# Other hold lengths in the plan of the three side PSUM banks of a two-layer transformer kernel

## The chip, the cores and the metric

The kernel runs on one core of a Trainium2 chip. The metric is the time of one execution on the device in microseconds (us). The core has five engines with a queue each: TensorE (PE, with its weight loads shown apart as PEld), VectorE (DVE), ScalarE (ACT), GpSimd (POOL) and SyncE (SP), which here only issues transfers. They meet through semaphores. TensorE writes its results into PSUM, which has 8 banks of 128 x 512 float32.

## The reference

Two transformer layers follow each other on x of 2 x 1024 x 288, in float32. Each layer has 16 heads of 18 columns and a hidden layer of 1152. Layer 0 is, cut short:

```
ada = silu(c) @ W_ada + b_ada            # six rows of 288: shift, scale, gate, twice
h = layernorm(x) * (1 + scale_msa) + shift_msa
q, k, v = split(h @ W_qkv + b_qkv)
attn = softmax(q * D**-0.5 @ k.T)        # per head, 1024 x 1024
x = x + gate_msa * ((attn @ v) @ W_proj + b_proj)
h = layernorm(x) * (1 + scale_mlp) + shift_mlp
x = x + gate_mlp * (gelu(h @ W_fc1 + b_fc1) @ W_fc2 + b_fc2)
```

Layer 1 has the same form, but its attention is over the 16 heads at each position (nthd,ntkd->nthk). The kernel computes it in small cells; the change does not touch it.

## The kernel before

**Stages.** Conditioning, norms and the queries and keys of the first pairs come first. Then the attention loop of layer 0 runs (method `attention` of each engine), from about 57 to 470 us. The MLP of layer 0, the attention of layer 1 and its MLP follow.

**Pairs and slots.** The loop takes two heads together, which makes 16 pairs over the two batch rows (NPAIR). A pair needs 8 slots (SLOTS), one for each block of 128 keys; pair p has slots 8p to 8p + 7. In each slot ScalarE takes two exponents of 128 x 1024 (L1478), over scores that TensorE has computed (L1743), and TensorE adds the weighted values (L1755). The softmax subtracts a maximum for each row. It is computed ahead: TensorE computes the scores once more in another orientation (L1716) and VectorE reduces each 128 x 512 result to a row maximum (L968). Four of these stand in each slot, called S, and they are for the pair 12 slots later (S_LEAD). After a pair's last maximum VectorE reduces them once more (neg_max, L975), POOL scales and splits them, TensorE turns them (M, L1723) three slots ahead of the pair, ScalarE copies them out of PSUM (L1467), and SP moves them into the pair's stack (L584).

**Pieces and stacks.** Queries and keys come in pieces of up to 126 rows (P, L1707, seven matmuls). Each has two halves, one 24 and one 20 slots ahead of the first pair that uses it. From slot 0 on, pieces are computed in slots 0, 4, 16, 20, 32, 36, 40, 44, 48, 52, 64, 68, 80, 84, 96 and 100. ScalarE copies them (L1458), POOL splits them into two float16 parts (L751, L753), and SP copies 12 groups of rows into the stack of each pair (L578), one transfer after another. POOL also splits one job of weights in each of the pairs 1 to 9 (L710 to L716), between its share of the maxima and the next piece. SP issues the load of a job behind the stacks of pair p + 2.

**Results.** At a pair's end ScalarE copies its sums (L1487), TensorE turns them (O, L1731) in slot 8p + 9, and VectorE divides by the sum of the exponents (L985, L989), behind the four reductions of that slot.

**Banks.** Banks 2 to 5 hold the scores, bank 6 the weighted sum. Everything else, S, P, M and O, shares banks 0, 1 and 7 (SIDE_BANKS). Which of them a step takes is worked out when the program is built, by `plan_banks`. It walks through the steps in TensorE's order and keeps for each bank a time until which it is taken, in slots. A step takes the bank that is free first and keeps it for HOLD of its kind. In the running kernel these lengths are nothing but the choice of bank: before each step TensorE waits until the bank's user before it has been read (`side`, `project`, `freed`). For S that is its reduction, for P its copy by ScalarE, for M the copy of the maxima, for O the division. V and A are steps ahead of the scores.

**Order.** TensorE's order within a slot is written out by hand: the weighted sum of the slot before (W), the first two matmuls of a piece (P0), S0, S1, O or M or V, the rest of the piece (P1 to P3), the scores of the next slot's first half (A), S2, the scores of its second half (B), S3. A waits for the first exponent of the present slot and B for the second, since the scores take their banks. ScalarE's order in a slot is its two exponents (in the first slot of a pair with the copy of the sums between them), then a copy of a piece, then that of the maxima.

Of the kernel before, what the change touches and what calls it, by code (L numbers as in the profile page):

```python
# [12 lines left out]
P = 128  # L13
# [34 lines left out]
def hidden_blocks_kernel(nc, x, cond, qkv_w, qkv_b, proj_w, proj_b, fc1_w, fc1_b, fc2_w, fc2_b,  # L48
                         ada_w, ada_b, identity, ones_rows, lo_rows, max_rows, zeros, out):
    gelus = [ACT.Gelu_apprx_tanh, ACT.Gelu]  # L50
    with ExitStack() as ctx:
# [341 lines left out]
        MLP_AT = {6: 0, 8: 1, 10: 2, 12: 3}  # L393
        S_LEAD, M_LEAD, P_LEADS, O_LAG = 12, 3, (24, 20), SLOTS + 1
        ALL_SLOTS = range(SLOTS - P_LEADS[0], NPAIR * SLOTS)
        HOLD = {"S": 0.45, "P": 1.3, "M": 1.2, "O": 2.0, "V": 0.6, "A": 1.0}
        EARLY_BANKS, SIDE_BANKS = (0, 1, 7, 2, 3, 4, 5, 6), (0, 1, 7)
        SCORES_FIRST = -1
        PE_ORDER = ['W', 'P0', 'S0', 'S1', 'O', 'P1', 'P2', 'P3', 'A', 'S2', 'B', 'S3']
# [38 lines left out]
        def plan_banks():  # L438
# [5 lines left out]
            for s in ALL_SLOTS:  # L444
                maxima, others = maxima_of(s), other_of(s)
                order = [x for k in PE_ORDER for x in (part_of(s) if k == 'P0' else maxima[int(k[1]):int(k[1]) + 1] if k[0] == 'S' else others if k == 'O' else [])]
                for i, step in enumerate(order):
                    now = s + i / 6
                    b = min(EARLY_BANKS if s < SCORES_FIRST - 1 else SIDE_BANKS if s < TAIL_FROM else (7,), key=lambda k: (max(at[k], now), at[k]))
                    bank_of[step], user_before[step] = b, last[b]  # L450
                    at[b], last[b] = max(at[b], now) + HOLD[step[0]], step
            return bank_of, user_before, last
# [1543 lines left out]
```

## Time and profile before

| what | us |
|---|---|
| median of the 3 runs | 881.64 |
| lowest and highest | 879.52, 886.72 |
| span of the profiled execution | 881.9 |
| TensorE busy in it | 777.5 (88%) |
| VectorE busy | 644.7 (73%) |
| ScalarE busy | 525.2 (60%) |
| GpSimd busy | 279.9 (32%) |

The profile records one execution, whose own time is its span. In the rows below, a line number is one of the kernel, `out<-in` are the names of what is written and read, xcount is the number of instructions in the row, and brackets or the field behind a bar give the time the engine was idle just before and what ended that. Starts are in us from the start of the span.

### The profile page before, as it was taken

Reading aid. Unit: us, or ns where it says so; the run is one execution under the profiler, and the core shown is the slowest. Engines: PE = TensorE matmul, PEld = TensorE weight load, DVE = VectorE, ACT = ScalarE, POOL = GpSimd, SP = SyncE. Lnnn points to the kernel's source line nnn. Section 1 sums busy time; section 2 is a strip of 40 time slices with the busy share of each in tenths; the row PEclk is TensorE's granted clock in tenths of the full one; section 3 lists DMA queues with packets and bytes.
Section 4 is the critical chain, followed back from the end, with each engine's and each line's share of the span. In section 5 each row is a group of like instructions: output and inputs, shape, how many; then the busy total and the mean of one; then the engine's idle time right before and its main releaser. Section 6 shows DMA issues by size and latency. Waiting matters only on the chain.

```text
span 881.9 us, 16499 instructions
## 1 busy us (share of the span) xinstructions
PE 777.5 (88%) x6096; PEld 361.8 (41%) x6096; DVE 644.7 (73%) x1280; ACT 525.2 (60%) x731; POOL 279.9 (32%) x367
## 2 busy tenths in 40 slices
PE   1578989899997989898898999999979985999997
PEld 0244222222221222222235465566646664566565
DVE  4979798988886898988826855746687897764522
ACT  4444676777775776777785725635547734635631
POOL 4320111214563422011024337241223465341122
PEclk9998899999999999999999999999989996999999
DMA  7312000111112110000040010101676721000000
GB/s 219 88 37 70 12 28 28 29 48 30 36 32 59 38 30 20 22 21 21 2 111 2 11 54 30 28 13 50 158 173 167 184 61 28 8 15 14 27 27 28
DMA packets 52143, 45.35 MB, mean 51 GB/s; under 512 B 23914, under 2 KB 41252, under 8 KB 52071
## 3 DMA queue, kind: packets, MB, share of 16 engines
q1 hardware_dynamic: 47629, 36.35, 16.1%
q10 hardware_dynamic: 4442, 8.04, 2.8%
q8 instruction: 45, 0.74, 0.3%
q14 instruction: 27, 0.22, 0.1%
HBM read 27.66 MB, written 9.46 MB: 42 GB/s over the span
## 4 chain that ended last, share of the span: by engine, by line
PE 55%; DVE 25%; ACT 5%; issue 4%; POOL 4%; DMA 3%; SPq 2%; ACTq 1%; DVEq 0%; POOLq 0%
PE ps L1888 12%; DVE row_max L968 11%; PE ps L1755 10%; PE ps L1716 8%; PE ps L1867 7%; PE ps L1654 4%; PE ps L1743 3%; PE ps L1707 3%; DVE mlp_area L1123 2%; SPq L578 2%; PE ps L1672 2%; DVE probs L938 1%; DVE probs L942 1%; PE ps L1623 1%; ACT mlp_area L1519 1%
## 5 line engine op out<-in xcount | busy, mean ns | idle before, releaser
L968 DVE TENSOR_REDUCE row_max<-ps 128x1 f32<-128x512 f32 x512 | 320.9, 684 | 52.0 <-PE ps L1716 51.0
L1478 ACT ACTIVATE probs<-ps 128x1024 f32<-128x1024 f32 x256 | 249.1, 1018 | 57.9 <-PE ps L1743 57.2
L1716 PE MATMUL ps<-stack_area 54*128 54x512 f16 x512 | 144.7, 390 | 28.3 <-DVE row_max L968 20.1
L1755 PE MATMUL ps<-probs,mlp_area 128*32 128x512 f32 x1024 | 137.6, 609 | 0.0
L1743 PE MATMUL ps<-stack_area 56*128 56x512 f16 x512 | 111.1, 385 | 7.2 <-ACT probs L1478 7.2
L1888 PE MATMUL ps<-w_fc,mlp_area 128*128 128x288 f16 x864 | 109.4, 289 | 4.7 <-DVE mlp_area L1123 4.7
L1716 PEld LDWEIGHTS ps<-stack_area 54*128 54x128 f16 x512 | 35.6, 93 | 186.9 <-DVE row_max L968 172.1
L1867 PE MATMUL ps<-mlp_area,w_fc 128*128 128x512 f16 x504 | 110.8, 379 | 0.8 <-ACT mlp_area L1519 0.8
L1519 ACT ACTIVATE mlp_area<-ps 128x512 f32<-128x512 f32 x72 | 42.9, 595 | 97.9 <-PE ps L1867 95.4
L1888 PEld LDWEIGHTS ps<-w_fc,mlp_area 128*128 128x128 f16 x864 | 84.6, 99 | 28.3 <-DVE mlp_area L1123 3.9
L771 POOL TENSOR_SCALAR neg_scaled<-neg_max 128x16 f32<-128x16 f32 x16 | 4.0, 253 | 273.6 <-DVE neg_max L975 273.6
L1867 PEld LDWEIGHTS ps<-mlp_area,w_fc 128*128 128x128 f16 x504 | 48.6, 98 | 60.7 <-ACT mlp_area L1519 4.3
L881 POOL TENSOR_TENSOR probs<-probs,ada (+2 forms) x31 | 25.2, 813 | 139.6 <-DVE probs L1138 139.3
L1138 DVE SCALAR_TENSOR_TENSOR probs<-ps,fc_bias 128x288 f32<-128x288 f32 x31 | 14.2, 457 | 75.3 <-PE ps L1888 75.3
L1123 DVE SCALAR_TENSOR_TENSOR mlp_area<-mlp_area 128x512 f16<-128x512 f32 x72 | 49.9, 701 | 17.7 <-ACT mlp_area L1523 17.5
L1523 ACT ACTIVATE mlp_area<-mlp_area 128x512 f16<-128x512 f32 x72 | 45.4, 630 | 2.7
L1743 PEld LDWEIGHTS ps<-stack_area 56*128 56x128 f16 x512 | 29.7, 94 | 36.3 <-ACT probs L1478 14.6
L942 DVE SCALAR_TENSOR_TENSOR probs<-probs,rstd,ada 128x288 f32<-128x288 f32 x64 | 37.0, 578 | 8.0 <-DVE probs L938 0.9
L1707 PE MATMUL ps<-tokens 128*126 128x512 f16 (+1 forms) x140 | 40.4, 413 | 0.4 <-ACT tokens L1449 0.4
L938 DVE SCALAR_TENSOR_TENSOR probs<-x_sb,mean_var,ada 128x288 f32<-128x288 f32 x64 | 36.4, 569 | 2.0 <-DMA ada<-ada_rows 1.1
L1654 PE MATMUL ps<-mlp_area,w_qkv 128*126 128x512 f16 (+1 forms) x147 | 35.2, 395 | 0.8 <-ACT mlp_area L1393 0.8
L1755 PEld LDWEIGHTS ps<-probs,mlp_area 128*32 128x32 f32 x1024 | 20.2, 108 | 37.0 <-issue 36.1
(174 smaller groups left out, 1072.3 us busy)
## 6 DMA issues: line engine op xcount, KB each, us to landing
stack_area<-tokens SPq DMA_DIRECT2D x124, 36.0 KB
qkv_rows<-part_area ACTq DMA_DIRECT2D x14, 252.0 KB
qkv_rows<-probs ACTq DMA_DIRECT2D x10, 252.0 KB
x_sb<-in_x SPq DMA_DIRECT2D x4, 576.0 KB, 7.5
w_raw<-in_L_cond_W_fc SPq DMA_DIRECT2D x4, 576.0 KB
tokens<-qkv_rows SPq DMA_DIRECT2D x64, 36.0 KB
v_sb<-qkv_rows SPq DMA_DIRECT2D x16, 144.0 KB
w_raw<-in_L_cond_fc_w SPq DMA_DIRECT2D x4, 576.0 KB
```

The costliest lines, as they stand in the source:

```text
L942: nc.vector.scalar_tensor_tensor(hn[u], xn[u], rstd[:, bass.ds(t, 1)], ada[:, b, s, :], ALU.mult, ALU.add).then_inc(h_ready[ph], 1)
L968: nc.vector.reduce_max(row_max[:, p % 2, t, j, half:half + 1], bank(bk), AX.X).then_inc(max_done, 1)
L1123: nc.vector.scalar_tensor_tensor(gs[:, f, 1, :], g_sb[f % 2], HS, gs[:, f, 0, :], ALU.mult, ALU.subtract).then_inc(g_split, 1)
L1478: nc.scalar.activation(probs[:, n % 2, 2 * c:2 * c + 2, :].rearrange("p h n -> p (h n)"), ps[:, 2 + 2 * c:4 + 2 * c, :].rearrange("p b n - ...
L1519: nc.scalar.activation(g_sb[f % 2], bank(2 + f % 2), gelus[l], scale=UN).then_inc(g_ready, 1)
L1654: mm = nc.tensor.matmul(bank(2 + n % 2)[0:end - first, :], w_qkv[:, w, first:end], piece_columns(i)[:, a, :], start=(x == 0), stop=(x == l ...
L1707: mm = nc.tensor.matmul(bank(bk)[0:rows], w_qk[:, w, row:row + rows], hT_all[:, a, t0:t0 + 512], start=(i == 0), stop=(i == len(PRODUCTS) ...
L1716: nc.tensor.matmul(bank(bk), stacks[rows, p % RING, 0, t * P:(t + 1) * P], stacks[rows, p % RING, 1, half * 512:(half + 1) * 512], start=T ...
L1743: mm = nc.tensor.matmul(bank(2 + 2 * c + j), stacks[rows, p % RING, 1, n * P:(n + 1) * P], stacks[rows, p % RING, 0, c * 512:(c + 1) * 512 ...
L1755: mm = nc.tensor.matmul(bank(6)[at:at + VW, :], v_pad[:, TB * (p // BPAIR) + n, 2 * (p % BPAIR) + j, :], probs[:, n % 2, 2 * c + j, :], st ...
L1867: mm = nc.tensor.matmul(bank(2 + f % 2), w_fc1[:, w, f * P:(f + 1) * P], h2T[:, a, :], start=(i == 0), stop=(i == len(PRODUCTS) - 1))
L1888: mm = nc.tensor.matmul(bank(4 + i % 2)[:, 0:C], gs[:, f, a, i * P:(i + 1) * P], w_fc2[:, w, f, :], start=(f == 0 and (a, w) == (0, 0)), s ...
```

## The change

One line of the plan gives the hold lengths of a maximum (S), a half piece (P), turned maxima (M) and turned results (O). They change from 0.45, 1.3, 1.2 and 2.0 slots to 0.5, 1.0, 0.6 and 1.1. V and A stay. The plan then gives some steps another bank and another user before them.

```
--- before.py
+++ after.py
@@ -393,7 +393,7 @@
         MLP_AT = {6: 0, 8: 1, 10: 2, 12: 3}
         S_LEAD, M_LEAD, P_LEADS, O_LAG = 12, 3, (24, 20), SLOTS + 1
         ALL_SLOTS = range(SLOTS - P_LEADS[0], NPAIR * SLOTS)
-        HOLD = {"S": 0.45, "P": 1.3, "M": 1.2, "O": 2.0, "V": 0.6, "A": 1.0}
+        HOLD = {"S": 0.5, "P": 1.0, "M": 0.6, "O": 1.1, "V": 0.6, "A": 1.0}
         EARLY_BANKS, SIDE_BANKS = (0, 1, 7, 2, 3, 4, 5, 6), (0, 1, 7)
         SCORES_FIRST = -1
         PE_ORDER = ['W', 'P0', 'S0', 'S1', 'O', 'P1', 'P2', 'P3', 'A', 'S2', 'B', 'S3']
```

## Rows read from the trace of the kernel before

**Rows 1.** Page, part 4: shares of the chain that ended last.
```profile
PE 55%; DVE 25%; ACT 5%; issue 4%; POOL 4%; DMA 3%; SPq 2%; ACTq 1%; DVEq 0%; POOLq 0%
```

**Rows 2.** Windows (stretch, length, busy PE, PEld, DVE, ACT, POOL, clock, DMA).
```profile
92.38:439.08 346.70, 315.30 (x2115) 84.34 (x2114) 298.76 (x502) 250.97 (x274) 96.72 (x129) 0.99 0.10 28
```

**Rows 3.** Waits, 95 to 440 us (total, times, longest).
```profile
PEld ps L1716 <- DVE row_max L968: 164.9, 241, 1.7
```

**Rows 4.** Page, part 5: the reductions (busy, mean ns, idle before).
```profile
L968 DVE TENSOR_REDUCE row_max<-ps 128x1 f32<-128x512 f32 x512 | 320.9, 684 | 52.0 <-PE ps L1716 51.0
```

**Rows 5.** Timeline, TensorE, slots 34 and 35 (start, length).
```profile
189.59 1.06 PE L1755 MATMUL ps<-probs,mlp_area 128*32 128x512 f32 x8
190.59 0.43 PE L1716 MATMUL ps<-stack_area 54*128 54x512 f16 x2
...
191.88 0.39 PE L1716 MATMUL ps<-stack_area 54*128 54x512 f16 x1 [0.65 <-DVE row_max L968]
...
192.48 0.39 PE L1716 MATMUL ps<-stack_area 54*128 54x512 f16 x1
192.80 1.06 PE L1755 MATMUL ps<-probs,mlp_area 128*32 128x512 f32 x8
...
195.28 1.06 PE L1755 MATMUL ps<-probs,mlp_area 128*32 128x512 f32 x8
```

**Rows 6.** Timeline, VectorE, slots 34 and 35.
```profile
190.77 0.46 DVE L989 TENSOR_TENSOR tokens<-ps,o_recip 128x288 f32<-128x288 f32 x1
191.14 2.47 DVE L968 TENSOR_REDUCE row_max<-ps 128x1 f32<-128x512 f32 x4
194.22 1.89 DVE L968 TENSOR_REDUCE row_max<-ps 128x1 f32<-128x512 f32 x3 [0.60 <-PE ps L1716]
```

**Rows 7.** Timeline, TensorE, S2 in slots 10 and 114.
```profile
120.80 0.39 PE L1716 MATMUL ps<-stack_area 54*128 54x512 f16 x1 [0.56 <-DVE row_max L968]
...
435.68 0.39 PE L1716 MATMUL ps<-stack_area 54*128 54x512 f16 x1 [0.56 <-DVE row_max L968]
```

**Rows 8.** Timeline, TensorE, slots 37 and 38.
```profile
200.11 0.62 PE L1716 MATMUL ps<-stack_area 54*128 54x512 f16 x2
...
202.19 1.07 PE L1755 MATMUL ps<-probs,mlp_area 128*32 128x512 f32 x8
...
204.36 0.39 PE L1716 MATMUL ps<-stack_area 54*128 54x512 f16 x1 [0.56 <-DVE row_max L968]
...
204.90 1.06 PE L1755 MATMUL ps<-probs,mlp_area 128*32 128x512 f32 x8
```

**Rows 9.** Timeline, ScalarE, slots 37 to 39.
```profile
201.37 1.01 ACT L1467 ACTIVATE tokens<-ps 4x1024 f16<-4x1024 f16 x1 [0.43 <-PE ps L1723]
202.29 3.74 ACT L1478 ACTIVATE probs<-ps 128x1024 f32<-128x1024 f32 x4
```

**Rows 10.** Timeline, TensorE, S2 in slots 6 and 110.
```profile
109.28 0.39 PE L1716 MATMUL ps<-stack_area 54*128 54x512 f16 x1 [0.56 <-DVE row_max L968]
...
424.17 0.39 PE L1716 MATMUL ps<-stack_area 54*128 54x512 f16 x1 [0.57 <-DVE row_max L968]
```

**Rows 11.** Timeline, POOL, SP and TensorE, the way to slot 60.
```profile
221.77 0.25 POOL L771 TENSOR_SCALAR neg_scaled<-neg_max 128x16 f32<-128x16 f32 x1 [12.34 <-DVE neg_max L975]
...
249.44 3.12 POOL L710 TENSOR_SCALAR w_raw<-w_raw 128x1152 f32<-128x1152 f32 x1 [0.79 <-DMA w_raw<-c_zeros]
...
271.39 0.70 SPq L578 DMA_DIRECT2D stack_area<-part_area  x1
...
273.58 0.39 PE L1716 MATMUL ps<-stack_area 54*128 54x512 f16 x2 [3.63 <-DMA stack_area<-part_area]
```

**Rows 12.** Windows, slot 61 (columns as in rows 2).
```profile
275.27:279.33 4.06, 4.06 (x25) 1.02 (x24) 2.86 (x6) 2.08 (x4) 3.10 (x1) 0.74 0.09 33
```

**Rows 13.** Timeline, SP and TensorE, the stack of pair 11, slot 76.
```profile
319.60 0.70 SPq L578 DMA_DIRECT2D stack_area<-part_area  x1
...
322.22 0.39 PE L1716 MATMUL ps<-stack_area 54*128 54x512 f16 x2
```

More of the change, by code:

```diff
@@ L395, in hidden_blocks_kernel @@
         ALL_SLOTS = range(SLOTS - P_LEADS[0], NPAIR * SLOTS)
-        HOLD = {"S": 0.45, "P": 1.3, "M": 1.2, "O": 2.0, "V": 0.6, "A": 1.0}
+        HOLD = {"S": 0.5, "P": 1.0, "M": 0.6, "O": 1.1, "V": 0.6, "A": 1.0}
         EARLY_BANKS, SIDE_BANKS = (0, 1, 7, 2, 3, 4, 5, 6), (0, 1, 7)
```

## The prediction

> **What bounds the kernel now.** Start with the chain of work that ended last [rows 1]: TensorE holds 55% of it, VectorE 25%. The change touches only the layer-0 attention loop, so the next view is the busy time between the first and the last slot that can differ, 92.38 to 439.08 us [rows 2]: TensorE is busy for 315.30 of 346.70 us, VectorE for 298.76, ScalarE for 250.97. No engine is full, so the loop must be read by its waits. They go both ways: TensorE's loads for the maxima's scores wait 164.9 us in all for row_max, and before the 512 reductions VectorE idles 51.0 us for those same scores [rows 3, 4]. That is a ring: three banks are too few, or wrongly handed round.
>
> The timeline shows the ring. Slot s runs from its weighted sum (L1755, order mark W) to the next one: W, two maxima (S0, S1), turned results or maxima (O or M), scores A, S2, scores B, S3. Slot 34 begins at 189.59 and slot 35 at 192.80, 3.21 us later; slot 36 begins at 195.28, 2.48 us later [rows 5]. In slot 34, S0 and S1 start at 190.59 (W takes 1.00). VectorE finishes the turned results at 190.77 + 0.46 = 191.23 and reduces S0 from 191.14 on. A reduction takes 0.68 us [rows 4], and four in a row take 2.47, so one follows another after (2.47 - 0.68) / 3 = 0.60 [rows 6]. S0's ends at 191.82, and S2 starts at 191.88; S1's ends at 192.42, and S3 starts at 192.48 [rows 5, 6]. So S2 waited for S0 and S3 for S1, each with 0.06 between a reduction's end and the load. W follows S3 after 0.32. Then VectorE runs dry: it idles 0.60 until 194.22, which is 1.42 after slot 35's W [rows 6].
>
> The floor of a slot follows: W, S0, its reduction from 1.42 on, 0.68 + 0.06, S3, 0.32, next W: 2.48 us. Slot 35 is at it. It holds wherever S3 takes the bank of S0 (three users back).
>
> **The change, step by step.** No instruction, DMA or order on any engine is added, removed or moved. Other banks are chosen, so the instructions on TensorE wait for other earlier users. I worked the planner's loop through, step after step, for both sets of hold lengths. From slot -1 on, 190 maxima now wait for the maximum two users back and 249 for three back; afterwards 60 and 364. The cause is the 2.0 and 1.2 slots for O and M: their bank is counted as taken so long that the maxima take turns on the other two. The first changed wait is in slot 1; all before it, and everything after the maxima end in slot 115, only shifts. Where neither S2 nor S3 is changed I expect nothing.
>
> 1. *Second slot after each O* (slots 10, 18, ... 114; 14 of them). Before: all four maxima wait two back. After: S2 takes O's bank, S3 that of S0. In slot 34 O's bank is free at 191.23, so S2 goes at 191.29 and not 191.88; S3 waits for S0's reduction and goes at 191.88 and not 192.48; W comes 0.60 earlier [rows 5, 6]. VectorE has then four reductions in hand until 193.62, and S0 of slot 35 arrives at 192.20 + 1.42 = 193.62, so its idle 0.60 is gone. S2 of slot 35, which now waits for slot 34's S3, can go at 193.68, and slot 35 keeps 2.48. Slots of the same kind stand at the first and last of the 14 [rows 7], with the same wait. 14 x 0.60 = 8.4 us.
> 2. *Slot after each M* (6, 14, ... 110; 14). Before: S2 waits for S0, S3 has M's bank. Slot 38 runs from 202.19 to 204.90, 2.71 us, with S2 at 204.36 after 0.56 of waiting [rows 8]. After: S0 takes M's bank, S3 that of S0, so its floor is 2.48, a gain of 0.23. The cover is ScalarE: B needs the second of the exponents of slot 38, which begin at 202.29, one each 0.91 ((3.74 - 1.02) / 3), so the second ends near 202.29 + 0.91 + 1.0 = 204.20 [rows 9]. That alone would leave B at about 204.26, S3 at 204.48, the gain at 0.11. But in the 8 of the 14 that have pieces in the slot before M, S1 no longer waits two back, and M comes about 0.23 earlier (S0 and S1 take 0.62 us together in slot 37 and 0.39 where neither waits) [rows 8, 13], with it the copy of the maxima (now 201.37) and both exponents. There I take 0.23. In the other 6 M stays, and I take 0.20 between 0.11 and 0.23, nearer the upper end since the wait of S2 there is the same 0.56 to 0.57 [rows 10]. 8 x 0.23 + 6 x 0.20 = 3.0 us.
> 3. *Slot of M or O behind pieces* (1, 5, 17, 21, ...): S0 takes the pieces' bank, M or O that of S3. But S3 still waits for S1, one reduction after S0: 2.48 + 0.60 = 3.08, which is what slot 37 has now: its S0 is at 200.11, so its W was 1.00 earlier at 199.11, and the next is at 202.19 [rows 8]. Nothing. Slots with pieces keep their plan.
>
> Gross: 11.4 us.
>
> **What is given back.** The loop also waits for pairs' stacks. POOL splits pieces and weights in one queue, SP issues the 12 stack transfers of each pair in another. In slot 60 TensorE waits 3.63 us until 273.58 for pair 9 [rows 11]. Back from there: the last of the 12 issues ends at 271.39 + 0.70 = 272.09; they follow pieces that POOL splits after a weight job that began at 249.44, and that one waited not for the loop but for its own transfer (0.79) [rows 11]. That transfer was issued behind pair 8's stacks, and these behind POOL's job after 221.77, where POOL had waited 12.34 us for neg_max: there the loop still sets the pace. So the stacks of pair 9 come earlier only by what the loop gains up to slot 43; what it gains in slots 46, 50, 54 and 58, 0.23 + 0.60 + 0.23 + 0.60 = 1.7 us, turns into a longer wait in slot 60, about 5.3 us. Pair 11 is the other: its last issue ends at 319.60 + 0.70 = 320.30; with the 1.49 us of pair 9 from there to TensorE's start, it is there at 321.79, and slot 76 wants it at 322.22: 0.43 to spare [rows 11, 13]. The chain starts at slot 67, and slots 70 and 74 gain 0.83, so 0.4 is lost. Bounds: 0 (if transfers land quicker) and 0.83.
>
> Sum: 11.4 - 1.7 - 0.4 = 9.3 us, of the profiled execution's span of 881.9. The median of the runs shown is 881.64, the same within 0.3, so I forecast 881.6 - 9.3 = 872.3.
>
> **The clock at slot 60.** After the wait, slot 61 took 4.06 us at a granted clock of 0.74 [rows 12], so part of it ran at 1.2 GHz and part at 2.4; a slot with M has 3.08 elsewhere [rows 8]. The sum keeps this cost of 1.0 us. As the wait grows from 3.6 to 5.3 us, the cost may come once more or fall into the wait itself, so I vary it by 1.0 each way. The Trainium skill (TensorE: Matmul & The Clock Gate, Part 1) says that an idle array falls to half clock, and that the moment depends on the phase of a free-running monitor, so that the loss varies from run to run. By that rule the longer wait may bring the second loss, which is the first rival below; the trace agrees with it as far as the one drop behind the one long wait goes.
>
> **Rivals.**
> - *One more stretch at 1.2 GHz* behind the longer wait: 872.3 + 1.0 = 873.3. For it: slot 61 [rows 12]. Against it: the wait grows by half only. Chance 0.10.
> - *The gain up to slot 60 is all swallowed there.* If POOL and SP are not pulled forward (a weight transfer landing late already at slot 43), only slots 62 to 114 count. Slots 6 to 42 gain 5 x 0.60 + 3 x 0.23 + 2 x 0.20 = 4.1 and slots 46 to 58 gain 1.7, so 11.4 - 5.8 - 0.4 = 5.2 is left: 876.4. For it: the wait on a transfer at 249.44. Against it: 12.34 us of slack at 221.77 [rows 11]. Chance 0.20.
> - *Step 1 yields half*, because ScalarE's exponents become the ring. For it: B, and so ScalarE, sits between S2 and S3. Against it: two exponents fill 2 x 0.91 = 1.8 of a slot's 2.48 us [rows 9]. 4.2 us less: 876.5. Chance 0.12.
> - *No give-back*: 881.6 - 11.4 = 870.2. Against it: the wait in slot 60 is already there. Chance 0.07.
> - *Slower*: S0 of the slot after M now stands behind ScalarE's copy of the maxima, and A stands behind S0. The copy ends at 201.37 + 1.01 = 202.38, S0 wants the bank at 203.19, 0.81 to spare where S3 had 2.2 [rows 8, 9]. If the copy came d later than that, each of 14 slots would grow by d - 0.81; it decides from d = 0.81 + 9.3 / 14 = 1.5. Two exponents of 1.02 ahead of the copy would make d 2.04 and the sum 14 x 1.23 - 9.3 = +7.9: 889.5. ScalarE's order has the copy behind the exponents of its own slot, as now, so it should not happen. Chance 0.04.
> - *Nothing changes* (TensorE's order, not the banks, holds it): 881.6. Against it: the waits on row_max to the hundredth. Chance 0.02.
>
> **How the numbers follow.** The forecast has the remaining 0.45. Its own range is 869.5 to 875: 1.0 each way for the clock, 0.7 for step 2, 0.4 for pair 11, and the spread of runs. A measurement here can tell about 1% (8.8 us) from no change, so the line is at 872.8, close to the forecast. Of its 0.45 I put 0.38 below the line, of the second stretch's 0.10 a half below it, and with the 0.07 without give-back and 0.03 where less is swallowed than worked out, faster has 0.53. Within 1%: 0.42. Slower: 0.05. The range of 8 in 10 reaches on one side to the two rivals near 876.5, on the other to the one without give-back, with the spread of runs: 868.5 to 878.
>
> **What would show it.** In the profile after: slots of kind 1 at 2.61 (2.48 without pieces), of kind 2 at 2.48 to 2.6, slots of kind 3 still 3.08; VectorE's idle time before row_max down from 51.0 us to some 42; S2 in kind 1 no longer waiting 0.56 to 0.65; slot 60 waiting about 5.3 us; the stage after 439 us of unchanged length, starting 9 us earlier. Wrong if W does not come earlier although S3 does, if ScalarE's wait for scores does not shrink, or if S0 behind M waits for ScalarE.

## The result and the profile after

The median of the changed kernel is 871.31 us (6 runs, 868.77 to 873.11). The kernel before, run beside it six times, has 884.56. One of these six took 1435.45 us and is left out as slow; the other five have a median of 882.54, and the ratio is taken to them. The ratio is 0.9872, with a 95% interval of 0.9848 to 0.9897: faster by 1.3%, or 11.2 us. The profiled execution has a span of 866.8 us against 881.9. It was the quickest of its six.

First the chain of work that ended last, to hold against [rows 1]. VectorE's share fell from 25% to 21%, and in the list by line its reductions (row_max) fell from 11% to 7%.

```profile
PE 54%; DVE 21%; ACT 7%; POOL 6%; issue 5%; DMA 3%; SPq 3%; ACTq 1%; DVEq 0%; POOLq 0%
```

The windows of the loop (columns as in [rows 2]): from the weighted sum that begins slot 1 to the one that ends slot 115.

```profile
92.10:428.11 336.01, 319.39 (x2115) 82.16 (x2114) 297.79 (x502) 249.06 (x274) 96.72 (x129) 0.99 0.10 29
```

The loop lost 346.70 - 336.01 = 10.7 us; the instructions are the same. The other 4.4 of the 15.1 us between the two spans lie outside it. 4.1 of them lie behind it and go with less time at 1.2 GHz there (last section). The waits in the loop, 95 to 430 us (total, times, longest), answer to [rows 3], and the page's group of reductions (busy, mean ns, idle before) to [rows 4]:

```profile
PEld ps L1716 <- DVE row_max L968: 127.3, 231, 1.7
DVE row_max L968 <- PE ps L1716: 36.3, 71, 4.6
PE ps L1716 <- DMA stack_area<-part_area: 4.9, 2, 4.6
```

```profile
L968 DVE TENSOR_REDUCE row_max<-ps 128x1 f32<-128x512 f32 x512 | 319.6, 684 | 41.1 <-PE ps L1716 40.7
```

The loads' wait for row_max fell from 164.9 to 127.3 us, and VectorE's idle time before the reductions from 51.0 to 40.7. Slot by slot it looks so on TensorE, in slots 34 and 35 (timeline, start and length; compare [rows 5]):

```profile
186.30 1.07 PE L1755 MATMUL ps<-probs,mlp_area 128*32 128x512 f32 x8
187.30 0.39 PE L1716 MATMUL ps<-stack_area 54*128 54x512 f16 x2
...
187.84 0.39 PE L1716 MATMUL ps<-stack_area 54*128 54x512 f16 x1
...
188.47 0.39 PE L1716 MATMUL ps<-stack_area 54*128 54x512 f16 x1
188.78 1.06 PE L1755 MATMUL ps<-probs,mlp_area 128*32 128x512 f32 x8
...
191.27 1.06 PE L1755 MATMUL ps<-probs,mlp_area 128*32 128x512 f32 x8
```

And on VectorE (compare [rows 6]):

```profile
184.64 2.48 DVE L968 TENSOR_REDUCE row_max<-ps 128x1 f32<-128x512 f32 x4 [0.24 <-PE ps L1716]
187.04 0.25 DVE L985 RECIPROCAL o_recip<-ps 128x16 f32<-128x16 f32 x1
187.32 0.46 DVE L989 TENSOR_TENSOR tokens<-ps,o_recip 128x288 f32<-128x288 f32 x1
187.72 4.97 DVE L968 TENSOR_REDUCE row_max<-ps 128x1 f32<-128x512 f32 x8
```

Slot 34 takes 188.78 - 186.30 = 2.48 us, where it took 3.21. S2 starts 1.54 after W (before 2.29) and no longer waits, and VectorE has eight reductions without a gap where it idled 0.60.

With the starts of all the loop's weighted sums the 10.7 us come apart. "Kind 1" are the 14 second slots after O (10, 18, ... 114), "kind 2" the 14 slots after M (6, 14, ... 110).

| what, us gained | forecast | measured |
|---|---|---|
| kind 1 | 8.4 | 9.25 (7 x 0.60 and 7 x 0.72) |
| kind 2 without slot 62 | 2.8 | 2.78 (8 x 0.22, 5 x 0.20) |
| slot 62 | 0.2 | -0.05 |
| slot 60 | -1.7 | -1.17 |
| slot 61 | 0 | -0.11 |
| slot 76 | -0.4 | -0.26 |
| slot 1 | 0 | 0.24 |
| loop | 9.3 | 10.69 |

Every other slot kept its length to 0.01 us. The 0.24 of slot 1 isn't the banks': a stretch at 1.2 GHz ends in or beside that slot. The slot took 2.81 us with 0.70 of it at 1.2 GHz (before), 2.56 with 0.22 (after), and 2.49 where the stretch ended ahead of it (the new lengths below slot 44). With the new lengths in slots 44 to 59 only, where slot 1 has the old plan, it took 2.57.

### The profile page after: what moved, and what is told of

It reads as the page before. It is cut to its first block, busy times and chain, and to the rows that moved or that the text cites. A ratio compares the mean times of both kernels' runs of the same rounds, so it can differ in the third digit from the quotient of the medians.

```text
span 866.8 us, 16499 instructions
## 1 busy us (share of the span) xinstructions
PE 779.7 (90%) x6096; PEld 358.5 (41%) x6096; DVE 643.5 (74%) x1280; ACT 523.4 (60%) x731; POOL 280.0 (32%) x367
## 4 chain that ended last, share of the span: by engine, by line
PE 54%; DVE 21%; ACT 7%; POOL 6%; issue 5%; DMA 3%; SPq 3%; ACTq 1%; DVEq 0%; POOLq 0%
PE ps L1888 12%; PE ps L1755 10%; PE ps L1716 7%; DVE row_max L968 7%; PE ps L1867 7%; PE ps L1654 4%; PE ps L1743 4%; PE ps L1707 3%; SPq L578 3%; DVE mlp_area L1123 2%; ACT probs L1478 2%; DVE probs L938 2%; DVE probs L942 2%; PE ps L1623 1%; ACT mlp_area L1519 1%
## 5 line engine op out<-in xcount | busy, mean ns | idle before, releaser
L968 DVE TENSOR_REDUCE row_max<-ps 128x1 f32<-128x512 f32 x512 | 319.6, 684 | 41.1 <-PE ps L1716 40.7
L1743 PE MATMUL ps<-stack_area 56*128 56x512 f16 x512 | 109.2, 388 | 8.3 <-ACT probs L1478 7.8
L1743 PEld LDWEIGHTS ps<-stack_area 56*128 56x128 f16 x512 | 26.8, 94 | 40.4 <-ACT probs L1478 24.1
L1707 PE MATMUL ps<-tokens 128*126 128x512 f16 (+1 forms) x140 | 42.2, 428 | 0.4 <-ACT tokens L1449 0.4
```

What stands on the lines that cost most here:

```text
L968: nc.vector.reduce_max(row_max[:, p % 2, t, j, half:half + 1], bank(bk), AX.X).then_inc(max_done, 1)
L1707: mm = nc.tensor.matmul(bank(bk)[0:rows], w_qk[:, w, row:row + rows], hT_all[:, a, t0:t0 + 512], start=(i == 0), stop=(i == len(PRODUCTS) ...
L1743: mm = nc.tensor.matmul(bank(2 + 2 * c + j), stacks[rows, p % RING, 1, n * P:(n + 1) * P], stacks[rows, p % RING, 0, c * 512:(c + 1) * 512 ...
```

## The experiments

"Loop" below is the time from slot 1's weighted sum to slot 116's. It is 346.70 us in the kernel before.

**O alone, M alone, P alone.** Which length brings what?

```
 before  HOLD = {"S": 0.45, "P": 1.3, "M": 1.2, "O": 2.0, ...}
 o_only  HOLD = {"S": 0.45, "P": 1.3, "M": 1.2, "O": 1.1, ...}
 m_only  HOLD = {"S": 0.45, "P": 1.3, "M": 0.6, "O": 2.0, ...}
 p_only  HOLD = {"S": 0.45, "P": 1.0, "M": 1.2, "O": 2.0, ...}
```

> Only the hold length of the turned results (O) goes from 2.0 to 1.1 slots; S, P and M keep the old ones. By the planner this gives just the slot after each O the new waits (S2 takes O's bank, S3 that of S0, in slots 10, 18, ... 114) and the slot behind it. Theory of bank waits: slots 10, 26, ... (no pieces in the O slot) from 3.08 to 2.49, slots 18, 34, ... from 3.21 to 2.61 and not to 2.49, since O still starts late behind S1 there; the slots after M keep 2.71. Gross 14 x 0.60 = 8.4 us, of which slots 50 and 58 (1.2) turn into waiting in slot 60: the loop ends about 7 us earlier, ratio about 0.992. Rival (the four lengths act together, a bank more in the rotation is what helps): about half of the 11 us, 5 or 6, with other slots changed too.

Measured: ratio 0.9928 (0.9899 to 0.9956), loop 7.95 us shorter. Kind 1 gained 0.60 in each of 14 slots, 8.4 in all; slot 34 went from 3.21 to 2.61. Slots 60 and 61 gave back 0.55, and not the expected 1.2: the weights ahead of the job on POOL landed 0.7 us sooner than in the kernel before (see the give-back below). In its own slots this is step 1 as it was forecast.

> Only M goes from 1.2 to 0.6 slots: S0 of the slot after M takes M's bank, S3 that of S0. Theory of bank waits with ScalarE as the cover: slots 14, 30, ... (no pieces before) from 2.71 to 2.50; slots 6, 22, 38, ... from 2.71 to about 2.60 and not to 2.49, since M starts no earlier there and the second exponent holds scores B. Gross 8 x 0.11 + 6 x 0.21 = 2.1 us, net just under 2, ratio 0.998. Rival (S0 behind ScalarE's copy of the maxima makes the slot longer): slots after M over 2.71, the kernel slower.

Measured: ratio 0.9976 (0.9954 to 0.9999), loop 2.23 us shorter, of it 2.03 in kind 2. Without pieces a slot gained 0.20, behind pieces only 0.12 to 0.13. The timeline shows B, the second scores, waiting for ScalarE in slot 6, which has 2.58:

```profile
110.24 0.39 PE L1743 MATMUL ps<-stack_area 56*128 56x512 f16 x2 [0.23 <-ACT probs L1478]
```

So the forecast's cover was there: as long as M comes late because S1 waits in the slot behind pieces, ScalarE holds B. The forecast had 0.11 for that case.

> Only P goes from 1.3 to 1.0 slots: in the O or M slot behind pieces S0 takes the pieces' bank, S1 and O or M go three back. My prediction gave this step nothing, and these slots should indeed stay at 3.08. Theory after the result: O starts 0.23 earlier after W there, the scores of S2 behind it come in time for VectorE, and the slot after it has 3.09 and not 3.21: 7 x 0.12 = 0.8 us, with M slots giving nothing; net 0.7 us, ratio about 0.999. Rival (the prediction as written): no slot changes its length, 0.0 us.

Measured: ratio 0.9994 (0.9974 to 1.0015), which can't be told from nothing, and in the loop -0.04. But its slots aren't those of before: the seven slots of kind 1 that follow pieces and O (18, 34, 42, ...) went from 3.21 to 3.08. In VectorE's timeline, slots 33 and 34, first before and then with P alone, the difference can be seen:

```profile
187.93 2.65 DVE L968 TENSOR_REDUCE row_max<-ps 128x1 f32<-128x512 f32 x4 [0.25 <-PE ps L1716]
190.49 0.25 DVE L985 RECIPROCAL o_recip<-ps 128x16 f32<-128x16 f32 x1
```

```profile
188.82 2.48 DVE L968 TENSOR_REDUCE row_max<-ps 128x1 f32<-128x512 f32 x4 [0.25 <-PE ps L1716]
191.22 0.25 DVE L985 RECIPROCAL o_recip<-ps 128x16 f32<-128x16 f32 x1
```

The four reductions take 2.65 us before and 2.48 here, where no small gap is among them. In slot 33 O starts 0.23 earlier, as S1 doesn't wait; the later maxima of that slot are in time, and the division in slot 34 comes at W + 1.02 (191.50, W at 190.48) instead of W + 1.18 (190.77, W at 189.59). All this was won and then lost in slots 61 and 62, which took 4.74 and 3.22 instead of 4.06 and 2.71. The windows row of slot 61:

```profile
275.78:280.52 4.74, 4.74 (x25) 1.36 (x25) 2.81 (x6) 2.17 (x4) 3.69 (x2) 0.50 0.08 29
```

The granted clock is 0.50 in all of the slot, 1.2 GHz. In slot 60 it had the same wait as before (3.62 us), so TensorE was at 1.2 GHz for longer (here all of slot 61, before about half of it [rows 12]) without a longer wait.

**New lengths in some slots only.** Is the gain ahead of slot 60 given back there?

```
 at[b], last[b] = max(at[b], now) + (NEW_HOLD if 44 <= s < 60 else HOLD)[step[0]], step   # new_44_59
 at[b], last[b] = max(at[b], now) + (NEW_HOLD if s < 44 else HOLD)[step[0]], step         # new_below_44
```

> All four new hold lengths, but only for steps of slots 44 to 59; all other slots keep the old plan. They gain in slots 46, 50, 54 and 58: 0.22 + 0.72 + 0.22 + 0.59 = 1.75 us. Theory (the stacks of pair 9 depend only on the loop up to slot 43): slot 60 begins 1.75 us earlier and waits that much longer, slot 62 begins within 0.3 us of the kernel before, ratio 1.000. Rival (the gain is kept, as POOL and SP are pulled along): slot 62 begins 1.7 us earlier, ratio 0.998.

Measured: ratio 0.9995 (0.997 to 1.002). Slots 44 to 59 gained 1.76 us; slots 60 and 61 lost 1.51 of it, and 0.26 remained. TensorE's wait in slot 60:

```profile
274.06 0.61 PE L1717 MATMUL ps<-stack_area 54*128 54x512 f16 x2 [4.89 <-DMA stack_area<-part_area]
```

> All four new hold lengths, but only for steps below slot 44. Theory: these gains are kept through slot 60, since POOL's chain starts at neg_max of slot 43: 3 x 0.22 (after M, with pieces) + 2 x 0.21 + 3 x 0.59 + 2 x 0.72 and 0.25 in slot 1 = 4.5 us, slot 44 begins 4.5 earlier and so does slot 62, the wait in slot 60 stays at 3.6 us; ratio 0.995. Rival (slot 60 swallows all that is gained before it): slot 62 begins where it did, ratio 1.000.

Measured: ratio 0.9954 (0.9938 to 0.997). The gain was 4.76 us at slot 44, 4.84 at slot 62 and 4.86 at the end, and the wait in slot 60 was 3.44 us. (The expected 4.5 took one of the slots of kind 1 for 0.59 that has 0.72.) So POOL and SP are pulled forward by what the loop gains up to slot 43, and by nothing of what comes after.

**The other order on POOL.** If the wait in slot 60 comes from the weight job ahead of the piece in POOL's queue, then the piece ahead of the job must take it away. The edit goes into POOL's part of the loop (`split_part` is the piece, `split_weights` the job), once with the old lengths and once with the new ones:

```
                     for p in range(NPAIR):
-                        if p + 2 in FIRST_PAIR:
-                            split_part(FIRST_PAIR.index(p + 2))
                         if p + 1 < NPAIR:
                             split_maxima(p + 1)
                         if p:
                             split_attended(p - 1)
+                        if p + 3 in FIRST_PAIR:
+                            split_part(FIRST_PAIR.index(p + 3))
                         if 0 <= p - FIRST_JOB < NJ - QKV_JOBS:
                             split_weights(...)
```

> The old plan of banks; on POOL the splitting of a piece is moved ahead of the weight job of the pair before (it stood behind it). Nothing else changes. Theory: the stacks of pair 9 are then issued about 10 us earlier, the wait of 3.6 us in slot 60 and the stretch at 1.2 GHz behind it are gone: slot 60 at 3.2 or less (2.6 is what slot 92 has) and slot 61 at 3.08, 3.8 + 1.0 = 4.8 us in all, ratio 0.9945. Rival (POOL's later work then comes late and the wait moves to another pair): under 2 us.

Measured, old lengths: ratio 0.9964 (0.9944 to 0.9984), loop 4.89 us shorter, 3.78 of it in slot 60 (2.61 instead of 6.39) and 0.98 in slot 61 (3.08 instead of 4.06).

> The new plan of banks with POOL's pieces ahead of the weight job, as in the run beside it. Theory: the wait of 4.6 us in slot 60 and that of 0.33 in slot 76 are gone; slot 60 at 2.61, slot 61 at 3.08, slot 62 at 2.5. Against the kernel before: the loop ends 12.5 (all gains of the banks, none given back) + 4.8 = 17.3 us earlier, ratio 0.980; against the changed kernel 6.3 us. The banks are then worth 12.5 us (this run against the one with the old plan), and not 11. Rival (no give-back in slot 60): the banks are worth the same 11 us with and without.

Measured, new lengths: 864.22 us, ratio 0.9805 (0.9778 to 0.9832), the fastest of all kernels here, and faster than both of the case. Its loop is 17.10 us shorter than before. The new banks alone are worth 17.10 - 4.89 = 12.2 us once nothing is given back; in the case they brought 10.7. TensorE in slots 60 and 61 (windows):

```profile
264.13:266.74 2.61, 2.39 (x17) 0.47 (x16) 2.58 (x6) 2.06 (x3) 0.66 (x4) 1.00 0.00 0
266.75:269.82 3.07, 2.98 (x25) 1.03 (x24) 3.07 (x6) 1.92 (x3) 2.99 (x4) 1.00 0.00 0
```

and SP, whose last issue for pair 9 starts 8.15 us earlier than in the changed kernel (there at 265.62), though its loop began 1.9 us later:

```profile
257.47 0.70 SPq L578 DMA_DIRECT2D stack_area<-part_area  x1
```

The wait is gone, and the cost of about 1.0 in the slot behind it with it: the clock stays at 1.00.

**Longer lengths, other bank numbers.** Is it who used the bank before, or which bank it is?

```
 long_holds     HOLD = {"S": 0.45, "P": 1.3, "M": 3.0, "O": 3.0, ...}        # plan of before otherwise
 banks_renamed  EARLY_BANKS, SIDE_BANKS = (1, 0, 7, 2, 3, 4, 5, 6), (1, 0, 7)  # with the new lengths
```

> The old plan with O and M held still longer (3.0 slots each; S 0.45 and P 1.3 stay). By the planner slots 3, 11, ... and 7, 15, ... then have all four maxima two back (28 slots), and so have the slots after M (14). Theory (a slot in which S3 waits for S1 cannot be shorter than W, S0, two reductions, S3: 2.48 + 0.60 = 3.08 us): the 28 go from 2.49 to 3.08, the 14 from 2.71 to about 3.1; some of slots 0, 4, 8 grow less. 28 x 0.6 + 14 x 0.37 = 22 us, the loop 22 us longer, ratio 1.025. Rival (the wait two back only costs where VectorE is also late from the division or ScalarE from a copy, as in the slots of this change): 5 us or less, ratio 1.005.

Measured: ratio 1.0209 (1.0172 to 1.0246), loop 17.08 us longer. 28 more slots (7, 11, 15, ... 115) went from 2.49 to 3.08, and those after M from 2.71 to 3.08. Slot 11 on TensorE:

```profile
125.47 0.39 PE L1716 MATMUL ps<-stack_area 54*128 54x512 f16 x1 [0.57 <-DVE row_max L968]
125.47 0.60 PE L1743 MATMUL ps<-stack_area 56*128 56x512 f16 x2
126.06 0.39 PE L1716 MATMUL ps<-stack_area 54*128 54x512 f16 x1
126.38 1.06 PE L1755 MATMUL ps<-probs,mlp_area 128*32 128x512 f32 x8
```

It is the wait of [rows 7] in a slot that didn't have it. The slots outside 60 and 61 lost 21.3 us in all, slot 1's 0.1 included; slots 60 and 61 gave 4.2 of it back, as a slower loop has less to wait for there.

> The new plan with banks 0 and 1 named the other way round: 360 of the 575 planned steps write another bank, but every step waits for the same earlier step. Theory (only the waits matter): the slots of the changed kernel to 0.02 us, ratio to the kernel before 0.987. Rival (which banks are written and read at the same time matters): other slot lengths, a difference of some us either way.

Measured: ratio 0.9885 (0.9859 to 0.9911), loop 335.78 us beside 336.01 of the changed kernel, with all slots of kinds 1 and 2 the same to 0.01. 360 of 575 steps stand in another bank, and nothing changes. Only the user before counts.

**The copy of the maxima late.** The forecast's slower rival has ScalarE's copy late, and is priced with two exponents ahead of it. Here one is put ahead: the copy stands behind the first exponent of the next slot, with the new lengths.

```
                     if c:
                         for step in other_of(s - 1):
                             if step[0] == "M" and step[1]:
                                 take_maxima(step[1], BANK_OF[step])
 ...
-                        if step[0] == "M":
+                        if step[0] == "M" and not step[1]:
```

> The new plan, with ScalarE's copy of the turned maxima moved behind the first exponent of the next slot (it stood ahead of it). This is the case of my slower rival. In the changed kernel's slot 38 the copy ends at 198.13 and S0 wants its bank at 199.18, 1.05 to spare. Moved, it would end near 199.4 and the second exponent near 200.3: S0 0.2 to 0.3 later, scores B 0.37 later. Theory: the 14 slots after M grow from 2.5 to 2.8 or 2.9, about 5 us, ratio to the kernel before 0.992 to 0.993. Rival (there is more room than I worked out): these slots stay at 2.5, ratio 0.987.

Measured: ratio 0.9885 (0.9849 to 0.9922), too wide to place it. The slots do: those of kind 2 have 2.72 behind pieces and 2.88 without (2.49 and 2.50 with the copy in its place), so the 13 beside slot 62 lost 2.78 + 1.01 = 3.8 us, and the loop is 338.91, 2.9 longer than with the change. Slot 14 on TensorE, and the copy on ScalarE:

```profile
132.62 1.07 PE L1759 MATMUL ps<-probs,mlp_area 128*32 128x512 f32 x8
134.01 0.39 PE L1720 MATMUL ps<-stack_area 54*128 54x512 f16 x2 [0.33 <-ACT tokens L1467]
```

```profile
132.04 1.02 ACT L1482 ACTIVATE probs<-ps 128x1024 f32<-128x1024 f32 x1 [1.47 <-PE ps L1747]
132.96 1.00 ACT L1467 ACTIVATE tokens<-ps 4x1024 f16<-4x1024 f16 x1
```

The copy ends at 133.96 and S0 starts at 134.01, 0.39 after it could. The mechanism of the slower rival is real, but one exponent ahead of the copy costs 0.2 to 0.4 in a slot. That does not turn the sum. Two exponents ahead, the case for which the forecast had 7.9 us more, were not tried.

## Why the prediction was nearly right, step by step

Forecast 872.3 us, measured 871.31. In the loop it was 9.3 against 10.7 us. Two terms were sized wrong, both to the same side: step 1 (8.4 against 9.25) and the wait in slot 60. That the two times lie within 1.0 us is partly luck. The forecast counts from 881.64 where the kernel before had 882.54 beside the changed one, and what lies behind the loop varied by up to 5 us between single executions.

**The ring of three banks: right.** In slots of kind 1, S2 and S3 waited for the maximum two users back. In the new plan S2 waits for O's division, five users back, and S3 for the maximum three back. Brought into 28 more slots, the wait for two back costs 0.60 each, as its removal brought 0.60 in all 14 slots with O alone. Slots of kind 3 kept 3.08 and slots with pieces their length, as forecast.

**Step 1 took 0.60 for all 14, and step 3 said "Nothing": here it failed.** Step 3 was right for its own slots, but not for those behind them. Where pieces are in the slot before O (7 of 14), S1 no longer waits, O starts 0.23 earlier, and VectorE reaches the division 0.16 sooner after W. So slot 34 has not the forecast 2.61 but 2.48. O alone gave 0.60 there, P alone 0.12 to 0.13, both together 0.72: 7 x 0.12 = 0.85 us more than forecast. The forecast had used this very shift for M in step 2 and not asked for it at O.

**Step 2: right in size, and in cause behind pieces.** 0.22 behind pieces (forecast 0.23) and 0.20 without (0.20). The second figure had been chosen between the bounds 0.11 and 0.23 and not worked out, so that it fits to the hundredth is luck. M alone gave 0.12 where M was late, the 0.11 of the forecast. In slot 38 both copy and exponents come earlier, seen from W at 198.18 (before 202.19): the copy 4.25 us sooner, W 4.01.

```profile
197.12 1.01 ACT L1467 ACTIVATE tokens<-ps 4x1024 f16<-4x1024 f16 x1 [0.20 <-PE ps L1723]
198.04 3.79 ACT L1478 ACTIVATE probs<-ps 128x1024 f32<-128x1024 f32 x4
```

**The give-back in slot 60: the mechanism right, the size off.** The way to slot 60 in the changed kernel, against [rows 11]: POOL, SP, TensorE (timeline).

```profile
216.81 0.25 POOL L771 TENSOR_SCALAR neg_scaled<-neg_max 128x16 f32<-128x16 f32 x1 [11.39 <-DVE neg_max L975]
...
243.69 3.12 POOL L710 TENSOR_SCALAR w_raw<-w_raw 128x1152 f32<-128x1152 f32 x1 [0.93 <-DMA w_raw<-c_zeros]
```

```profile
240.28 0.32 SPq L542 DMA_DIRECT2D w_raw<-c_zeros  x1
...
265.62 0.70 SPq L578 DMA_DIRECT2D stack_area<-part_area  x1
```

```profile
267.81 0.61 PE L1716 MATMUL ps<-stack_area 54*128 54x512 f16 x2 [4.59 <-DMA stack_area<-part_area]
```

The same issue before, from SP's timeline:

```profile
245.23 0.32 SPq L542 DMA_DIRECT2D w_raw<-c_zeros  x1
```

SP's issue moved by 245.23 - 240.28 = 4.95 us, POOL's first step by 221.77 - 216.81 = 4.96, and the loop's slot 44 by 220.04 - 215.09 = 4.95. So far it is one chain, as forecast. But POOL's job moved by 249.44 - 243.69 = 5.75: the weights were there 3.41 us after their last issue, not 4.21. These 0.80 are what the wait didn't grow. Slots 44 to 59 gained 1.76, and the wait grew by 4.59 - 3.63 = 0.96 = 1.76 - 0.80, to 4.6 and not to the forecast 5.3. The new lengths in slots 44 to 59 alone agree: the transfer took 3.67 there, and the wait grew by 1.26, near 1.76 - 0.54. So does O alone, where 1.19 - 0.71 gives the 0.48 by which the wait grew. In all eight changed kernels in which TensorE waits there for more than 3 us the same sum gives the growth of the wait to 0.04 us. The forecast had held the landing time fixed.

**Slot 76: right.** S0 waits 0.33 us for pair 11, and the slot lost 0.26 (forecast 0.4, bounds 0 and 0.83).

```profile
315.68 0.39 PE L1716 MATMUL ps<-stack_area 54*128 54x512 f16 x2 [0.33 <-DMA stack_area<-part_area]
```

**The clock at slot 60: the cost was kept in the sum, and it grew.** Windows of the end of slot 60 before, from the end of the wait on, which goes with [rows 12], and then of slots 60 and 61 after:

```profile
273.50:275.27 1.77, 1.69 (x8) 0.50 (x9) 1.28 (x3) 0.91 (x1) 0.00 (x0) 0.64 0.79 243
```

```profile
262.16:269.71 7.55, 2.96 (x17) 0.74 (x16) 2.89 (x7) 1.92 (x3) 1.78 (x5) 0.78 0.36 104
269.72:273.89 4.17, 4.17 (x26) 1.36 (x25) 2.61 (x6) 1.82 (x3) 3.36 (x2) 0.58 0.04 14
```

The clock has two levels, 1.00 and 0.50, so the time at 1.2 GHz is twice what is missing to 1.00. Before, that is 2 x 0.36 x 1.77 + 2 x 0.26 x 4.06 = 1.3 + 2.1 = 3.4 us, and after 2 x 0.22 x 7.55 + 2 x 0.42 x 4.17 = 3.3 + 3.5 = 6.8 us, twice as much. So the first rival, one more stretch at 1.2 GHz, came true in its condition and not in its price of 1.0 us. Of the 3.3 us in slot 60 only 1.9 lie behind the wait (269.71 - 267.81); the other 1.4 fell into the wait itself. Slot 60 grew by 1.17 where the wait grew by 0.96, and this 0.2 goes with the clock: the first two maxima behind the wait take 0.61 us together at 267.81, where they took 0.39 at 273.58 [rows 11]. Slot 61 has a clock of 0.58 instead of 0.74, but only 0.11 more time. M stands in slot 61 and came late by it. With that ScalarE's copy and the exponents of slot 62 were late (the first began at 274.15, 0.26 after W, where [rows 9] have 0.10), and B waited for ScalarE:

```profile
276.11 0.39 PE L1743 MATMUL ps<-stack_area 56*128 56x512 f16 x2 [0.30 <-ACT probs L1478]
```

That is why slot 62 has 2.76 and not 2.50, which it has with both edits, where the clock stays at 1.00. Slots 60 to 62 gave back 1.17 + 0.11 + 0.25 = 1.5 us against what the banks won, near the forecast 1.7. That it is near is luck: the wait grew by 0.96 and not by 1.7, and the clock took 0.2 + 0.11 + 0.25 = 0.56 more than before, where the forecast had it unchanged. The Trainium skill (TensorE: Matmul & The Clock Gate, Part 1) has the clock fall behind idle time, at a moment that depends on the phase of a monitor and not of the kernel. By that rule the size of the loss is no property of the wait, and the runs agree: after a wait of 3.6 us slots 61 and 62 took 6.77 us with the old plan and 7.96 with P alone, and with no wait 5.79. Slots 60 to 62 had about 6.8 us at 1.2 GHz with M alone, after a wait of 3.2 us, and 3.4 us with O alone, after 4.1.

**The rivals.** "One more stretch at 1.2 GHz" came, and cost 0.6 instead of 1.0 us. The gain up to slot 60 was not swallowed: new lengths below slot 44 kept all of it. The exponents didn't become the ring: kind 1 gained in full. "No give-back" was off by 1.8 us, what slots 60 to 62 and 76 took; the slots tell this, as its total of 870.2 lies as near to the measured 871.31 as the forecast does. "Slower" had a real mechanism, but the copy kept its place. "Nothing changes" lies outside the ratio's interval.

## What to carry to other kernels

When a few buffers are handed round by a planner, its numbers matter only through the distance to the user before; work out for each step which user that is, and how long it still has. Follow a step that comes earlier to all that stand behind it in its queue, also where its own slot doesn't get shorter. And before a gain is counted, look for the next wait on a chain that isn't paced by the place of the gain: here POOL's order held 4.9 us in the old plan, and with it mended the same banks were worth 12.2 us instead of 10.7.

## What was not expected

**What lies behind the loop varies with the clock, by up to 5 us.** The work from slot 116 on is the same in all kernels and follows in the same order. Its windows row (columns as in [rows 2]) is, before, after, with the new lengths below slot 44 and with both edits:

```profile
439.08:881.90 442.82, 408.15 (x3605) 250.44 (x3604) 277.75 (x623) 235.02 (x388) 158.90 (x208) 0.97 0.23 59
```

```profile
428.11:866.80 438.69, 405.33 (x3605) 248.80 (x3604) 278.06 (x623) 235.06 (x388) 158.90 (x208) 0.98 0.23 60
```

```profile
438.31:882.20 443.89, 408.96 (x3605) 250.67 (x3604) 278.17 (x623) 235.15 (x388) 159.26 (x208) 0.97 0.23 59
```

```profile
423.56:862.10 438.54, 403.95 (x3605) 248.28 (x3604) 277.98 (x623) 234.98 (x388) 158.84 (x208) 0.98 0.23 60
```

In twelve profiled executions it took 438.5 to 443.9 us. Where the granted clock was at 1.2 GHz for 14 to 17 us of it (three executions), it took 438.5 to 439.9; where for 22 to 28 (nine), 441.4 to 443.9. Before it was 24.2 us and after 17.1, so 7.1 us less go with 4.1 us less time. That the clock is all of it is not shown: two executions with 13.7 us at 1.2 GHz each still differ by 1.4 us. So a span of one execution can't weigh a change of 0.5% here. The slots can: their lengths repeat to 0.01 us from kernel to kernel.

**A transfer's landing varied by 0.9 us.** The weight transfer issued behind pair 8's stacks, for which POOL's job at 249.44 waits [rows 11], was there 3.3 to 4.2 us after its last issue began, in the nine executions in which POOL waited for it; the kernel before had the longest. What makes it so was not tried.
